# A graph layer on one core: the node chunk of a turn trails the edge chunk by seven chunks in place of eight

## The diff under test

All node stages have a lag smaller by one on every engine, and the waits that count chunks between node and edge work are moved by one with them. The look-up of where each node chunk's messages start is placed one turn earlier. `AHEAD`, the number of edge chunks past the node chunk that must have been stored before its window is loaded, is 1 in place of 2, and the flag that tests the drift of the sorted list compares entry 384 of each chunk with the chunk's first node number (`dst[512 i + 384] >= 512 i`) in place of entry 0 with that number less 512. The diff, cut to its core:

```diff
-    AHEAD = 2
-    assert CH + WIN <= (AHEAD + 1) * CH
+    AHEAD = 1
+    SOON = (AHEAD + 1) * CH - WIN
...
-                for t in range(SLOTS, NC + 9):
+                for t in range(SLOTS, NC + 8):
...
-                    if t == SLOTS + 1:
+                    if t == SLOTS:
                         find_nodes()
-                    if t >= 9:
-                        ewindow_rest(t - 9, (t - 9) % SLOTS)
+                    if t >= 8:
+                        ewindow_rest(t - 8, (t - 8) % SLOTS)
...
-                pipeline(sp, [(0, load), (9, load_messages), (9, load_x_columns), (2, load_weights), (3, load_restarts), (14, store_out)], at={})
+                pipeline(sp, [(0, load), (8, load_messages), (8, load_x_columns), (2, load_weights), (3, load_restarts), (13, store_out)], at={})
...
-                pipeline(act, [(11, deviation), (3, messages), (7, split_ewindow), (8, agg_columns), (11, normalise_first), (11, normalise_last),
+                pipeline(act, [(10, deviation), (3, messages), (6, split_ewindow), (7, agg_columns), (10, normalise_first), (10, normalise_last),
                                (2, hidden), (1, src_columns), (3, message_rows), (0, split_window), (3, store), (1, dst_columns),
-                               (8, update_hidden)], at={})
+                               (7, update_hidden)], at={})
...
-            own(dve.tensor_scalar(flags[:, CHECKS - 1:CHECKS], dst_f[:, 0:1], bound[:, 0:1], float(-CH), ALU.subtract, ALU.is_lt))
+            own(dve.tensor_scalar(flags[:, CHECKS - 1:CHECKS], dst_f[:, SOON:SOON + 1], bound[:, 0:1], 0.0, ALU.subtract, ALU.is_lt))
...
-                pipeline(dve, [(1, pick_columns), (11, factors), (1, window_rest), (11, shifts), (3, run_maximum), (7, end_nodes), (9, residual),
-                               (3, node_column), (7, pick_ends), (2, hidden_rest), (1, src_rest), (10, statistics), (10, moments)],
-                         at={2: find_rows, 3: find_ends, 5: find_starts, 6: keep_starts})
+                pipeline(dve, [(1, pick_columns), (10, factors), (1, window_rest), (10, shifts), (3, run_maximum), (6, end_nodes), (8, residual),
+                               (3, node_column), (6, pick_ends), (2, hidden_rest), (1, src_rest), (9, statistics), (9, moments)],
+                         at={2: find_rows, 3: find_ends, 4: find_starts, 5: keep_starts})
...
-                    if later(c, 7):
-                        pe.wait_ge(s_agg_T, c - 6)
+                    if later(c, 6):
+                        pe.wait_ge(s_agg_T, c - 5)
...
-                    pe.wait_ge(s_dst_T, edges_through(c + 7))
+                    pe.wait_ge(s_dst_T, edges_through(c + 6))
...
-                pipeline(pe, [(3, layer_2), (8, pick_ends), (9, update_2), (2, layer_1), (1, turn_rows), (3, turn_maxima), (1, pick_rows),
-                              (8, update_1), (9, turn_sums)], at={5: turn_starts})
+                pipeline(pe, [(3, layer_2), (7, pick_ends), (8, update_2), (2, layer_1), (1, turn_rows), (3, turn_maxima), (1, pick_rows),
+                              (7, update_1), (8, turn_sums)], at={4: turn_starts})
```

More of the change, by code:

```diff
@@ L870, in turn_rows @@
                         pe.wait_ge(s_src_lo, c)
-                    if later(c, 8):
-                        pe.wait_ge(s_sum, c - 7)
+                    if later(c, 7):
+                        pe.wait_ge(s_sum, c - 6)
                     for q in range(Q):
@@ L904, in layer_1 @@
                         pe.wait_ge(s_parts, 4)
-                    if later(c, 7):
-                        pe.wait_ge(s_upd, c - 6)
+                    if later(c, 6):
+                        pe.wait_ge(s_upd, c - 5)
                     pe.wait_ge(s_w_in[slot], landed(c, slot, SLOTS))
@@ L949, in update_1 @@
                     two = slot % 2
-                    pe.wait_ge(s_hid, edges_through(c + 7))
+                    pe.wait_ge(s_hid, edges_through(c + 6))
                     if later(c, 1):
@@ L959, in update_2 @@
                     pe.wait_ge(s_upd, c + 1)
-                    pe.wait_ge(s_src_lo, edges_through(c + 8))
+                    pe.wait_ge(s_src_lo, edges_through(c + 7))
                     if later(c, 1):
```

## What the kernel has to compute

```python
msg_in = jnp.concatenate([h[src], h[dst], w[:, None]], axis=1)
msg = jax.nn.relu(msg_in @ W1 + b1) @ W2 + b2
agg = jax.ops.segment_max(msg, dst, num_segments=n)
deg = jax.ops.segment_sum(jnp.ones((dst.shape[0],), jnp.int32), dst, num_segments=n)
agg = jnp.where((deg > 0)[:, None], agg, jnp.zeros((), h.dtype))
upd_in = jnp.concatenate([h, agg], axis=1)
y = jax.nn.relu(upd_in @ U1 + c1) @ U2 + c2
x = _layernorm(x + y, axis=-1)
```

## The kernel as it stood

| what | value |
|---|---|
| time before, median of 3 runs | 913.04 us (910.48 to 914.25) |
| the profiled execution: its time / its span | 913.67 us / 911.8 us |
| TensorE (PE) matmul busy | 864.5 us, 95% |
| VectorE (DVE) busy | 838.4 us, 92% |
| ScalarE (ACT) busy | 780.8 us, 86% |
| GpSimd (POOL) busy | 561.4 us, 62% |
| chain of work that ended last | PE 90%, DVE 3%, issue 2%, ACT 2%, DMA 2% |

### Its profile

The page is one execution under the profiler, slowest core; times in us unless marked ns, Lnnn a source line. Parts: engine busy times, 40 slices in busy tenths (PEclk is TensorE's granted clock), DMA queues, the critical chain, the costliest instruction groups (busy, mean ns, idle before and its releaser), DMA issues.

```text
span 911.8 us, 21941 instructions
## 1 busy us (share of the span) xinstructions
PE 864.5 (95%) x4808; PEld 696.7 (76%) x4808; DVE 838.4 (92%) x2702; ACT 780.8 (86%) x1577; POOL 561.4 (62%) x503
## 2 busy tenths in 40 slices
PE   0889999999999999999999999999999999999975
PEld 0668788788888888887888888878888888888743
DVE  7888999999999999999999999999999999999764
ACT  1567989899999899999999998999999999989765
POOL 7776666666666666666666666666676666662120
PEclk9989999999999999999999999999999999999998
DMA  8777677777777777777777778777777777785441
GB/s 263 190 210 224 199 237 219 234 239 222 237 228 228 236 217 234 237 221 238 228 231 239 216 233 243 211 238 239 217 241 230 221 245 220 226 247 175 139 138 55
DMA packets 216667, 199.36 MB, mean 219 GB/s; under 512 B 19134, under 2 KB 171898, under 8 KB 216628
## 3 DMA queue, kind: packets, MB, share of 16 engines
q1 hardware_dynamic: 187878, 145.03, 53.0%
q0 software_dynamic: 12624, 25.92, 11.3%
q10 hardware_dynamic: 16126, 28.01, 8.0%
HBM read 145.21 MB, written 53.67 MB: 218 GB/s over the span
## 4 chain that ended last, share of the span: by engine, by line
PE 90%; DVE 3%; issue 2%; ACT 2%; DMA 2%; ACTq 1%; SPq 0%; DVEq 0%
PE hid_ps L954 9%; PE src_ps L963 9%; PE hid_ps L895 7%; PE hid_ps L893 7%; PE hid_ps L894 7%; PE lo_ps L944 7%; PE hi_ps L944 7%; PE lo_ps L887 6%; PE hi_ps L887 6%; PE msg_ps L924 5%; PE src_ps L874 4%; PE small_ps L970 3%; PE msg_ps L893 2%; PE row_ps L970 2%; PE msg_ps L895 2%; PE msg_ps L894 2%
## 5 line engine op out<-in xcount | busy, mean ns | idle before, releaser
L291 POOL DMA_INDIRECT src_rows<-in_x_dram,src_idx x392 | 404.4, 1032 | 109.3 <-issue 96.2
L317 POOL TENSOR_TENSOR ewindow_lo<-ewindow,window_hi 128x640 fp32r<-128x640 f32 x98 | 153.7, 1568 | 224.8 <-DVE epick L762 224.8
L695 DVE TENSOR_SCALAR pick<-place,win_row 128x284 fp32r<-128x284 f16 (+3 forms) x490 | 153.2, 377 | 6.6 <-issue 6.4
L762 DVE TENSOR_SCALAR epick<-count,ewin_node 128x264 fp32r<-128x264 f16 (+4 forms) x490 | 139.0, 351 | 0.0
L944 PE MATMUL hi_ps<-epick,window_hi 128*128 128x264 f32 (+4 forms) x490 | 130.4, 288 | 7.7 <-issue 7.7
L887 PE MATMUL hi_ps<-pick,window_hi 128*128 128x284 f32 (+3 forms) x490 | 130.7, 293 | 7.0 <-DVE window_lo L702 7.0
L713 DVE TENSOR_TENSOR_SCAN max_T<-restart,max_T,spare_ps 128x512 f32<-128x512 bf16 x97 | 124.0, 1278 | 5.4 <-ACT spare_ps L530 5.3
L944 PE MATMUL lo_ps<-epick,ewindow_lo 128*128 128x264 f32 (+4 forms) x490 | 128.9, 296 | 0.0
L887 PE MATMUL lo_ps<-pick,window_lo 128*128 128x284 f32 (+3 forms) x490 | 120.6, 290 | 0.0
L954 PE MATMUL hid_ps<-x_T,u1a 128*128 128x512 f32 x196 | 106.1, 623 | 0.9 <-DVE hid_lo L686 0.9
L963 PE MATMUL src_ps<-hid_T,u 128*128 128x512 f32 x196 | 105.5, 620 | 0.0
(11 more groups left out here) (128 smaller groups left out, 2088.5 us busy)
## 6 DMA issues: line engine op xcount, KB each, us to landing
ewindow<-msg_rows SPq DMA_DIRECT2D x98, 330.0 KB, 3.8
window<-in_x_dram SPq DMA_DIRECT2D x98, 320.0 KB, 3.3
msg_rows<-max_rows ACTq DMA_DIRECT2D x98, 264.0 KB
x_T<-in_x_cols_dram SPq DMA_DIRECT2D x98, 256.0 KB, 3.9
out_dram<-out_rows SPq DMA_DIRECT2D x97, 256.0 KB, 4.1
place<-place_rows SPq DMA_DIRECT2D x98, 128.0 KB, 3.4
restart<-restart_rows SPq DMA_DIRECT2D x98, 128.0 KB
src_rows<-in_x_dram,src_idx POOLq DMA_INDIRECT x392, 3.7
```

What stands on the lines that cost most here:

```text
L291: pool.indirect_dma_start(out=src_rows[:, slot, q, :], out_offset=None, in_=x[:, :], in_offset=bass.IndirectOffsetOnAxis(ap=src_idx[:, c, ...
L317: pool.tensor_tensor(ewindow_lo[:, two, :, :], ewindow[:, slot, :, 0:D], window_hi[:, 2 + two, :, :].bitcast(F32), ALU.subtract).then_inc( ...
L695: last = dve.tensor_scalar(pick[:, two, at], place[:, slot, first:end], win_row[:, tile:tile + 1], None, ALU.is_equal)
L762: last = dve.tensor_scalar(epick[:, two, at], count[:, first:end], ewin_node[:, two, tile:tile + 1], None, ALU.is_equal)
```

## A guess before measuring

The prediction took TensorE, busy all of the time, to bound the middle, so only the ends could gain: 913.04 - 2.69 (one turn less) - 0.1 (shorter window wait) is 910.2 us, range 907.3 to 913.0.

## On the chip

The edit saved 0.67% of the run time.

| | before | changed |
|---|---|---|
| median, 6 runs each | 912.84 us (910.23 to 914.25) | 906.53 us (905.37 to 906.76) |
| profiled execution: span | 911.8 us | 904.7 us |
| mean granted clock of it | 0.989 | 0.993 |

The ratio is 0.9933, with a 95% interval of 0.9915 to 0.995: 6.1 us less (4.6 to 7.8), where 2.8 us were forecast.

What follows compares the result with a forecast made beforehand.

Steps and rivals of the forecast that it cites:

- the middle does not change: Middle turns: TensorE is busy 200.00 of 200.00 us, no work moves, so a turn lasts as long as before.
- a turn with edge work alone and one with node work alone become one turn of both: Pipeline ends: one turn less, 4.98 + 6.35 - 8.64 = 2.69 us saved, most of it idle time of the node turn.
- the wait should stay, or shrink by some tenths of a microsecond: Head, first node chunk: VectorE's 3.21 us wait for its window of stored messages shrinks by 0.1 us.
- The sum: Whole kernel: 913.04 us less 2.69 us for the saved turn and 0.1 us for the wait gives 910.2 us.
- the slower case: Head: list of starts no earlier, wait grows 4.98 us, further slip at lower clock, 920.3 us; slower by over 0.5%: chance 0.04.

## Review

### Why the prediction was wrong

**The cause.** The changed kernel took 6.1 us less. About 2.7 us of that is the one turn saved (3.1 us between the two traces). The remaining 3.4 us came from the head of the pipeline: TensorE's idle time at the first node chunk, the first turn in which it has node work beside edge work, fell from 3.57 to 2.21 us; the earlier look-up of where each node chunk's messages start saved about 0.6 us; and less of the head ran at the lower clock, worth about 1 to 2 us. Two runs show that this place is worth such an amount. With every turn kept and only the windows' loads issued one turn earlier, the old kernel took 4.0 us less (909.17 us, ratio 0.9956, interval 2.6 to 5.4 us). With the changed kernel's first load alone held back, so that TensorE was idle for 4.38 us in place of 2.21, about 4.5 us came back (910.88 us; by the two ratios 4.7 us, give or take 2).

**Right: the middle does not change.** TensorE was busy for 200.00 of 200.00 us before and after. Turns with both kinds of work took 786.58 / 91 = 8.644 us before and 794.94 / 92 = 8.641 us after.

**Right: a turn with edge work alone and one with node work alone become one turn of both, 4.98 + 6.35 - 8.64 = 2.69 us.** The three lengths came out as 4.98, 6.35 and 8.65 us, and the tail was 6.45 us shorter. With one turn put in instead, the node chunk nine behind, and a stall of about the old size (3.16 us), the kernel took 3.3 us more by the medians (2.3 to 6.7 us by the ratio's interval). Where the 2.69 us lie was misread in part: the prediction called them idle time of TensorE, most of it in the node turn and the rest in the edge turn. TensorE was busy for 4.68 of the node turn's 6.35 us and for 4.75 of the edge turn's 4.98 us, so 1.67 and 0.23 us were idle. The other 0.79 us are time for which it counts as busy in the two turns apart and which the full turn does not need (4.68 + 4.75 = 9.43 us against 8.64 us).

**Wrong: "the wait should stay, or shrink by some tenths of a microsecond. I take 0.1 us for it."** This is the step that failed: VectorE's wait for the first node chunk's window of stored messages, 3.21 us before, was to shrink by 0.1 us. It shrank by 1.88 us. The reasoning covered when the load of that window could be issued, and there it held: the lead over VectorE was 3.37 us before and 3.51 us after. It took the landing time as fixed. The first load landed after 6.58 us before and 4.85 us after, and VectorE's wait went from 3.21 to 1.33 us. With the node chunk eight or nine behind, the load landed after 6.58, 5.55 and 6.42 us, with it seven behind after 4.85, 3.76 and 3.61 us, one execution each. Why they differ was not isolated, and the distance of seven, eight or nine chunks need not be the reason. The two shortest landings were of loads that SyncE issued 4.4 and 5.6 us after it had begun to issue its previous ones, with the DMA engines at a share of 0.83 and 0.72; the other four went out 1.9 to 2.1 us after them, at shares of 0.82 to 1.01. Among these four only the 4.85 us of the changed kernel stand against 5.55 to 6.58 us. GpSimd's gathers, which run back to back through the head, are another candidate; no run tested either.

**Missing: the clock.** The sum priced idle time at its own length. The busy times by stretch of before showed a clock under 1.00 twice in the head, each time behind a pause of TensorE, and the prediction used it only for the slower case:

```profile
36.00:48.00 12.00, 10.93 (x57) 9.04 (x55) 10.10 (x23) 7.40 (x14) 9.26 (x10) 0.87 0.72 205
60.00:80.00 20.00, 16.52 (x79) 13.52 (x80) 16.35 (x42) 13.81 (x25) 13.07 (x12) 0.83 0.74 218
```

In the profiled executions the head lost 5.1 us of full clock before (spells of 3.4 and 6.8 us at half rate) and 1.7 us after (one of 3.4 us); the tails lost 5.2 and 5.4 us, so they do not tell the two apart. Over the timed runs the mean granted clock was 0.991 (25 runs) and 0.993 (19 runs) before, and 0.994 (6 runs) after. A line through 65 executions of six kernels (before with 25 runs, changed, and four others: the look-up alone moved, the loads alone moved, the changed kernel with the late look-up, the node chunk nine behind), with one slope for all and a level for each kernel, gives 0.79 us for each 0.001 of mean clock. So by this line the clock is worth about 1 to 2 us of the 6.1. Runs with the same listed clock of 0.993 differ by less than 6.1 us, as they should: 910.96 and 911.42 us before (medians of 10 and of 9), 906.63 us after (of 3), 4.3 to 4.8 us apart. The Trainium skill ("TensorE: Matmul & The Clock Gate", Part 1, "What's actually happening") says that the default state is throttled and that activity releases the throttle. The traces agree in that the lower clock came behind pauses: the 3.57 us pause was followed by 6.8 us at 1.2 GHz, the 2.21 us pauses by 3.4 us. The length of the pause alone does not give the length of the spell: with the look-up put back late, 2.33 us of idle time were followed by 6.8 us at 1.2 GHz, and in the old kernel with the look-up alone moved, 3.05 us were followed by none.

**Missing: the look-up moves into idle time.** The prediction treated the look-up as neutral. Its 1.4 us of VectorE work now fall into a turn in which VectorE had waited 1.69 us for ScalarE. Most of that wait goes with the spell at the lower clock just ahead of it: in the kernel with the node chunk nine behind, which had no spell there, it was 0.44 us. The two edge turns around the look-up took 12.39 us before, 11.36 us with the node chunk nine behind (late look-up, no low clock there), and 10.75 us after. So about 0.6 us of the 1.64 us is the look-up, and the rest is the spell at the lower clock at 36 to 39 us, which the changed kernel's execution lacked. In the changed kernel with the look-up put back late, the time was 907.61 us against 906.53 us, not clear of the noise.

**What stays open.** How much of the clock's part belongs to the change and how much to chance: the spell at 36 to 39 us came after the same pause in one execution (1.91 us) and not in another (1.92 us). The two profiled spans are 7.1 us apart and not 6.1; chance of this kind may be a part of that. Why the first load landed sooner is open too, so that part of the gain was luck as far as the prediction goes. The lead of the load, the landing time and the length of the spells are each known from one execution of a kernel.

### What to carry to other kernels

One chunk less of lag between two halves of a software pipeline is worth the edge turn plus the tail turn minus the full turn, and these three lengths can be read off the same instruction one turn apart. The head then needs a look of its own: a wait in the turn where the second half first joins can be paid in full, with the lower clock behind it, even where the middle keeps the engine full. When the first wait there is taken away, look at once for the next one behind it (here GpSimd's gathers, which stand ahead of its subtraction): with the windows' loads one turn earlier VectorE's wait of 3.21 us was gone, and TensorE was still idle for 1.94 us.

### What the hardware showed that was not expected

- Idle time of TensorE cost more than itself: with 2.2 us more of it at the first node chunk that turn took 2.80 us longer in the trace, and the kernel 4.4 to 4.7 us longer by the medians and the ratios, give or take 2 us.
- The same pause of 1.91 and 1.92 us was followed by 3.4 us at 1.2 GHz in one execution and by none in another.
- The same 330 KB load landed after 3.61 to 6.58 us in six executions, with the DMA engines at a share of 0.72 to 1.01 meanwhile.
- Executions of one kernel spread over 5.7 us (910.35 to 916.09 us, 25 runs), in step with a mean granted clock of 0.995 down to 0.987.
- GpSimd's gathers of 128 rows each went out one every 1.25 us for most of the head, so that four of them (5.0 us) filled a whole edge turn (4.98 us).
